# Linear attention with a gated FFN: the output projection takes the pair before last

**Profiler page.** The page is one execution under the profiler, slowest core; times in us unless marked ns, Lnnn a source line. Parts: engine busy times, 40 slices in busy tenths (PEclk is TensorE's granted clock), DMA queues, the critical chain, the costliest instruction groups (busy, mean ns, idle before and its releaser), DMA issues.

```text
span 1174.0 us, 38474 instructions
## 1 busy us (share of the span) xinstructions
PE 1079.8 (92%) x15187; PEld 754.6 (64%) x15187; DVE 853.8 (73%) x2082; ACT 723.6 (62%) x1342; POOL 620.5 (53%) x632
## 2 busy tenths in 40 slices
PE   5799999989999998999999999998999998999985
PEld 3566667666676666666666666665666666676654
DVE  5677787777777776787777778777777876777763
ACT  3566666665666665666666666665575655666652
POOL 4454554645555555555555555455465555555553
PEclk9699999999999999999999999999999999999996
DMA  4043422435233243422335333253433334233332
GB/s 126 17 65 49 84 56 56 85 50 78 52 77 64 57 79 49 85 56 57 84 49 85 53 79 61 53 85 52 77 61 80 57 56 78 51 76 56 62 69 44
DMA packets 273586, 76.52 MB, mean 65 GB/s; under 512 B 246784, under 2 KB 273024, under 8 KB 273408
## 3 DMA queue, kind: packets, MB, share of 16 engines
q1 hardware_dynamic: 273408, 74.06, 34.5%
HBM read 11.08 MB, written 4.19 MB: 13 GB/s over the span
## 4 chain that ended last, share of the span: by engine, by line
issue 36%; POOL 24%; PE 21%; DMA 11%; SPq 4%; ACT 2%; DVE 1%; POOLq 0%; ACTq 0%
POOL w_lo L382 12%; DMA oT_lo<-o_lo 11%; POOL o_lo L388 8%; SPq L311 3%; POOL hid_lo L393 3%; PE b_s L578 2%; ACT o_hi L804 2%; PE b_y L474 1%; PE b_q L474 1%; PE b_s L551 1%; PE b_k L476 1%; PE b_k L475 1%; PE b_q L476 1%; PE b_k L474 1%; PE b_q L475 1%
## 5 line engine op out<-in xcount | busy, mean ns | idle before, releaser
L388 POOL TENSOR_TENSOR o_lo<-o,o_hi 128x512 f16<-128x512 f32 x128 | 149.1, 1165 | 419.1 <-ACT o_hi L804 419.1
L382 POOL TENSOR_TENSOR w_lo<-weights,w_hi 128x512 f16<-128x512 f32 x256 | 292.5, 1164 | 1.2 <-ACT w_hi L791 1.2
L970 DVE SCALAR_TENSOR_TENSOR weights<-b_s,causal 128x512 f32<-128x512 f32 x256 | 177.0, 692 | 114.9 <-PE b_s L551 114.8
L760 ACT ACTIVATE q_sq<-b_q 128x512 f32<-128x512 f32 x128 | 76.6, 599 | 249.9 <-PE b_q L476 249.9
L791 ACT ACTIVATE w_hi<-weights 128x512 f16<-128x512 f32 x256 | 160.4, 627 | 53.7 <-DVE weights L970 53.7
L375 POOL TENSOR_TENSOR norm_inv<-norm_sq,minus_half 128x2 f32<-128x2 f32 x128 | 89.6, 700 | 77.4 <-DVE norm_sq L992 77.4
L578 PE MATMUL b_s<-v_hi,w_hi 128*128 128x66 f16 x1024 | 121.2, 195 | 2.4
L578 PE MATMUL b_s<-v_lo,w_hi 128*128 128x66 f16 x1024 | 120.4, 194 | 0.0
L578 PEld LDWEIGHTS b_s<-v_hi,w_hi 128*128 128x128 f16 x1024 | 95.4, 98 | 38.8 <-POOL w_lo L382 15.0
L578 PE MATMUL b_s<-v_hi,w_lo 128*128 128x66 f16 x1024 | 119.5, 194 | 0.0
L997 DVE SCALAR_TENSOR_TENSOR q_lo<-b_q,norm_inv,q_hi 128x512 f16<-128x512 f32 x128 | 96.1, 751 | 31.2 <-ACT q_hi L772 31.2
(11 more groups left out here) (193 smaller groups left out, 3118.0 us busy)
## 6 DMA issues: line engine op xcount, KB each, us to landing
x_in<-X SPq DMA_DIRECT2D x16, 256.0 KB, 4.5
x_res<-X SPq DMA_DIRECT2D x16, 256.0 KB, 3.6
out<-out_sb SPq DMA_DIRECT2D x16, 256.0 KB, 2.8
k_tok<-k_hi SPq DMA_TRANSPOSE x128, 2.4
k_tok<-k_lo SPq DMA_TRANSPOSE x128, 2.4
oT_hi<-o_hi SPq DMA_TRANSPOSE x128, 2.4
oT_lo<-o_lo SPq DMA_TRANSPOSE x128, 2.5
wv<-WvT SPq DMA_DIRECT2D x1, 512.0 KB, 3.8
```

Source lines behind the costliest of these rows:

```text
L382: pool.tensor_tensor(w_lo[:, h], weights[:, h], w_hi[:, h], ALU.subtract).then_inc(w_lo_ready[h], 1)
L388: pool.tensor_tensor(o_lo[:, :, :, :], o[:, :, :, :], o_hi[:, :, :, :], ALU.subtract)\
L970: dve.scalar_tensor_tensor(out=weights[:, h], in0=b_s[h][:, :].rearrange("p (c q) -> p c q", c=C), scalar=W_SCALE, in1=causal_all, op0=ALU ...
```

**Old kernel.**

| what | value |
|---|---|
| median of 3 runs | 1166.36 us (1166.3 to 1167.73) |
| profiled execution, its own time | 1175.7 us |
| its span in the trace | 1174.0 us |
| TensorE matmuls (PE) busy | 1079.8 us, 92% |
| TensorE weight loads (PEld) busy | 754.6 us, 64% |
| VectorE (DVE) busy | 853.8 us, 73% |
| ScalarE (ACT) busy | 723.6 us, 62% |
| GpSimd (POOL) busy | 620.5 us, 53% |
| mean granted TensorE clock | 0.98 of full speed |

**Task.**

```python
x = L0_attn_X                                   # (16, 512, 128)
xn = _layernorm(x, axis=-1)
# attention, 16 heads of 64, causal
q, k, v = (heads(Wq), heads(Wk), heads(Wv))     # from xn
q = q / max_over_tokens(norm(q));  k = k / max_over_tokens(norm(k))
num = cumsum(v) + einsum('bhnd,bhnde->bhne', q, cumsum(k[..., :, None] * v[..., None, :]))
den = arange(1, n + 1) + einsum('bhnd,bhnd->bhn', q, cumsum(k))
s = (num / den) @ Wo.T + bo
# feed-forward, dequantised weights, hidden size 384
g = _silu((_silu(xn @ wg.T) * (xn @ wu.T)) @ wd.T)
out = x + s * g
```

**Change tried.** The projection in pair u's slot takes pair u - 2 in place of u - 1. The four tiles on its way have two buffers each, chosen by u % 2, and the two semaphores of the turned copies are doubled likewise; the waits that protect the buffers look one pair further back. What depends on a batch's finished `b_y` moves by one pair: mixing, turning and adding the residual go from the second pair of the next batch (t = 1) to the third (t = 2), and the store and the loads of x behind them from t = 2 to t = 3. The chunk sums of the next batch's x (`sum_xn`, `copy_xc`, `split_xc`), which share the bank `b_t`, go from t = 2 to t = 1. At the end two projections are left to do.

```diff
-        o_hi = sb("o_hi", [P, C, 2, DH], F16)
-        o_lo = sb("o_lo", [P, C, 2, DH], F16)
-        oT_hi = sb("oT_hi", [P, C, P], F16)
-        oT_lo = sb("oT_lo", [P, C, P], F16)
+        o_hi = sb("o_hi", [P, 2, C, 2, DH], F16)
+        o_lo = sb("o_lo", [P, 2, C, 2, DH], F16)
+        oT_hi = sb("oT_hi", [P, 2, C, P], F16)
+        oT_lo = sb("oT_lo", [P, 2, C, P], F16)
...
             def turn_outputs(u):
-                if some(u):
-                    sp.wait_ge(y_part, u)
+                if some(u - 1):
+                    sp.wait_ge(y_part, u - 1)
                 sp.wait_ge(o_hi_ready, u + 1)
-                sp.dma_start(oT_hi[:, :, :], o_hi[:, :, :, :].rearrange("p c h e -> p (c h e)"), transpose=True)\
-                    .then_inc(oT_hi_in, 16)
+                sp.dma_start(oT_hi[:, u % 2], o_hi[:, u % 2].rearrange("p c h e -> p (c h e)"), transpose=True)\
+                    .then_inc(oT_hi_in[u % 2], 16)
...
-                    if t == 2:
+                    if t == 3:
                         if not first:
                             store(b - 1)
                             load_residual(b)
...
             def outputs_lo(u):
                 pool.wait_ge(o_hi_ready, u + 1)
-                if some(u):
-                    pool.wait_ge(oT_lo_in, 16 * u)
-                pool.tensor_tensor(o_lo[:, :, :, :], o[:, :, :, :], o_hi[:, :, :, :], ALU.subtract)\
+                if some(u - 1):
+                    pool.wait_ge(oT_lo_in[u % 2], 16 * (u // 2))
+                pool.tensor_tensor(o_lo[:, u % 2], o[:, :, :, :], o_hi[:, u % 2], ALU.subtract)\
                     .then_inc(o_lo_ready, 1)
...
-            def project_out(u, mixed_before):
+            def project_out(u):
                 t = u % NP
-                pe.wait_ge(oT_hi_in, 16 * (u + 1))
-                pe.wait_ge(oT_lo_in, 16 * (u + 1))
+                mixed_before = u // NP
+                pe.wait_ge(oT_hi_in[u % 2], 16 * (u // 2 + 1))
+                pe.wait_ge(oT_lo_in[u % 2], 16 * (u // 2 + 1))
...
-                    if t == 2 and not first:
+                    if t == 2 and not last:
+                        pe.wait_ge(xc_lo_ready, b + 2)
+                    if t == 3 and not first:
                         pe.wait_ge(out_ready, b)
-                    if t == 3 and not last:
-                        pe.wait_ge(xc_lo_ready, b + 2)
...
-                    if t == 1 and not first:
+                    if t == 1 and not last:
+                        sum_xn(b + 1)
+                    if t == 2 and not first:
                         turn_mixed(b - 1)
-                    if t == 2 and not last:
-                        sum_xn(b + 1)
...
-                    if not (first and t == 0):
-                        project_out(u - 1, b)
+                    if not (first and t < 2):
+                        project_out(u - 2)
                     attend_own(u, 1, half, pair)
...
-            project_out(NB * NP - 1, NB - 1)
+            project_out(NB * NP - 2)
+            project_out(NB * NP - 1)
...
             def copy_outputs(u):
                 act.wait_ge(o_ready, 2 * (u + 1))
-                if some(u):
-                    act.wait_ge(oT_hi_in, 16 * u)
-                    act.wait_ge(o_lo_ready, u)
+                if some(u - 1):
+                    act.wait_ge(oT_hi_in[u % 2], 16 * (u // 2))
+                    act.wait_ge(o_lo_ready, u - 1)
...
-                    if t == 2 and not last:
+                    if t == 1 and not last:
                         copy_xc(b + 1)
...
-                    if t == 1 and not first:
+                    if t == 2 and not first:
                         mix(b - 1)
...
-                    if t == 1 and not first:
+                    if t == 1 and not last:
+                        split_xc(b + 1)
+                    if t == 2 and not first:
                         add_residual(b - 1)
-                    if t == 2 and not last:
-                        split_xc(b + 1)
```

More of the change, by code:

```diff
@@ L257, in build @@
         o_lo_ready = sem("o_lo_ready")
-        oT_hi_in = sem("oT_hi_in")
-        oT_lo_in = sem("oT_lo_in")
+        oT_hi_in = [sem("oT_hi_in0"), sem("oT_hi_in1")]
+        oT_lo_in = [sem("oT_lo_in0"), sem("oT_lo_in1")]
         y_part = sem("y_part")
@@ L307, in turn_outputs @@
             def turn_outputs(u):
-                if some(u):
-                    sp.wait_ge(y_part, u)
+                if some(u - 1):
+                    sp.wait_ge(y_part, u - 1)
                 sp.wait_ge(o_hi_ready, u + 1)
-                sp.dma_start(oT_hi[:, :, :], o_hi[:, :, :, :].rearrange("p c h e -> p (c h e)"), transpose=True)\
-                    .then_inc(oT_hi_in, 16)
+                sp.dma_start(oT_hi[:, u % 2], o_hi[:, u % 2].rearrange("p c h e -> p (c h e)"), transpose=True)\
+                    .then_inc(oT_hi_in[u % 2], 16)
                 sp.wait_ge(o_lo_ready, u + 1)
-                sp.dma_start(oT_lo[:, :, :], o_lo[:, :, :, :].rearrange("p c h e -> p (c h e)"), transpose=True)\
-                    .then_inc(oT_lo_in, 16)
+                sp.dma_start(oT_lo[:, u % 2], o_lo[:, u % 2].rearrange("p c h e -> p (c h e)"), transpose=True)\
+                    .then_inc(oT_lo_in[u % 2], 16)
             load_x(0)
@@ L580, in attend_own @@
                 mm.then_inc(o_ps, 1)
-            def project_out(u, mixed_before):
+            def project_out(u):
                 t = u % NP
-                pe.wait_ge(oT_hi_in, 16 * (u + 1))
-                pe.wait_ge(oT_lo_in, 16 * (u + 1))
+                mixed_before = u // NP
+                pe.wait_ge(oT_hi_in[u % 2], 16 * (u // 2 + 1))
+                pe.wait_ge(oT_lo_in[u % 2], 16 * (u // 2 + 1))
                 if t == 0 and some(mixed_before):
                     pe.wait_ge(mixed_ready, mixed_before)
-                split_product(b_y[:, :], [w[:, t, :] for w in wo_p], (oT_hi[:, :, :], oT_lo[:, :, :]),
+                split_product(b_y[:, :], [w[:, t, :] for w in wo_p], (oT_hi[:, u % 2], oT_lo[:, u % 2]),
                               start=(t == 0), stop=(t == NP - 1)).then_inc(y_part, 1)
@@ L742, in body @@
                         scale_of_columns()
-                    if first and t == 1:
+                    if first and t == 2:
                         pe.wait_ge(wo_hi_ready, 1)
                         pe.wait_ge(wo_lo_ready, 1)
-                    if not (first and t == 0):
-                        project_out(u - 1, b)
+                    if not (first and t < 2):
+                        project_out(u - 2)
                     attend_own(u, 1, half, pair)
             batches(body)
-            project_out(NB * NP - 1, NB - 1)
+            project_out(NB * NP - 2)
+            project_out(NB * NP - 1)
             turn_mixed(NB - 1)
@@ L800, in copy_outputs @@
                 act.wait_ge(o_ready, 2 * (u + 1))
-                if some(u):
-                    act.wait_ge(oT_hi_in, 16 * u)
-                    act.wait_ge(o_lo_ready, u)
-                act.activation(o_hi[:, :, :, :], o[:, :, :, :], ACT.Copy).then_inc(o_hi_ready, 1)
+                if some(u - 1):
+                    act.wait_ge(oT_hi_in[u % 2], 16 * (u // 2))
+                    act.wait_ge(o_lo_ready, u - 1)
+                act.activation(o_hi[:, u % 2], o[:, :, :, :], ACT.Copy).then_inc(o_hi_ready, 1)
             def copy_xnT(b, bank):
```

**Predicted.** TensorE was taken to bound the kernel, busy 1079.8 of 1174.0 us. From 1166.4 us, 28 us of removed waits were subtracted and 2 us for moved mixing added: about 1140 us, range 1129 to 1159.

**After the run.** Change in run time: -2.7%.

The changed kernel takes 1134.16 us (1133.63 to 1136.22, 4 runs) against 1166.33 us before (1163.1 to 1167.73, 4 runs): a ratio of 0.9731, 95% interval 0.9708 to 0.9755, 32.2 us less.

What follows compares the result with a forecast made beforehand.

Steps and rivals of the forecast that it cites:

- all 38 waits go: TensorE before the output projection: using the low turned copy one pair later, about 9 us, removes all 38 waits, 34.3 us.
- 80 to 90% of them are kept, 28 us: TensorE: of the 34.3 us of waits for the low turned copy, 80 to 90% become gain, put at 28 us.
- The discount: Only 80 to 90% of 34.3 us counted; GpSimd's low half of head 1's weights then ends last before its product.
- two runs of 2.28 us: GpSimd's work on the lower half of the second head's weights: begins at 608.56, over at 610.84.
- the moved mixing costs 2 us: VectorE: mixing gate with projection moves from a batch's second to third pair, partly regained in the second; 2 us net.
- The bound of 10 us: VectorE, third pair: if none of the 0.69 us pass is hidden, 15 batches lose at most 10 us.
- the copy's route takes 3.79 us from issue to landing and is late by about 1 us: Low turn by DMA: issued at 607.38, landed 3.79 us later, projection at 611.30; landing late by about 1 us.
- The strongest way to the other side, 1174 us: The 34.3 us turn into waits for GpSimd and VectorE's 10 us stay: 1174 us; slower was given 0.05.

**Why the prediction was right, and where its steps were off.**

**The outcome.** Forecast were 1140 us, in a range of 1129 to 1159; measured 1134.16 against 1166.33, 32.2 us less where 26.4 were forecast. The main cause is that TensorE no longer stands still for the low turned copy of the outputs: those waits went from 34.3 us in 38 places to 4.6 us in one, and its waits of 2.2 us at the same matmul with no named releaser went too, together 31.9 us. These two traces are 39.5 us apart, since the profiled execution of before was a long one. A fairer pair is the kernel with the second buffers alone, which also waits 38 times and whose trace of 1166.8 us is near the median: against it the changed kernel's trace is 32.3 us shorter, 29.1 of TensorE's idle time and 3.2 of its matmuls' busy time. (It had the lower mean clock of the two, 0.984 against 0.987, which cost it some 3 us by the spans, an estimate.) With the kernel before altered only so that the projection does not need the low copy (same single buffers, same place of the projection, same DMAs) the time was 1133.85 us, the whole gain. With the second buffers alone and the projection where it was, the kernel took 1165.84 us.

**That all 38 waits go: right but for one.** The last projection of the program has no later pair to be put behind. Its wait was 5.3 us and is 4.6. It stood in the list of waits as the longest and should have been taken off the sum.

**That 80 to 90% of them are kept, 28 us: too low.** The discount was for GpSimd's low half of the weights of head 1, which ends close to its use (the forecast calls its two operations two runs of 2.28 us; they take 2.28 us together, and it counts them so). It held nothing back. The idle time of TensorE's weight loads ahead of that product did rise, from 15.0 us (55 times) to 21.5 us (70 times), but batches with few late landings lasted 67.4 to 67.5 us before and all of them last 67.3 to 67.8 now, so that rise cost nothing that can be seen. All the removable waits were kept, and a little more than their length, for which the forecast had no term: the first matmul of a projection adds 0.38 us to the chain behind a wait and 0.22 without one.

**That the moved mixing costs 2 us: it cost nothing.** It shifts time from one pair to the next. From one pair's high copy to the next one's, the second pair's slot was 8.74 us in undisturbed batches and is 8.44, the third's was 8.44 and is 8.73. The bound of 10 us was the right kind of bound, and the part gained back in the second pair was all of it.

**That the copy's route takes 3.79 us from issue to landing and is late by about 1 us: true of the row, not of the kernel.** The ordinary landing takes 2.5 us and comes before the projection. In 48 pairs of 128 it took 2.8 to 4.8 us, and 30.3 us of the waits were there. The row was taken from such a pair. The total of the waits came from the whole trace, so the forecast of the time did not suffer from it. In all 48 a packet of instruction fetch of 8 or 16 KB (the latter takes 1.12 us) was in flight with the turn, and in 2 to 4 of the 80 others. The Trainium skill, page DMA: Bandwidth & Descriptors, section Queues, rings and completion order, has each DMA engine finish a whole packet before it serves another queue. The trace agrees in kind, and the late landings, 1.35 us over the ordinary one in the mean, are later than one packet of 1.12 us explains. No run moved the fetches, so this cause of the late landings is not shown by experiment. The changed kernel has 48 late landings as well: they are hidden, not cured, since a projection now starts 7.3 to 9.6 us after its operand has landed in the middle 80% of the pairs.

**The strongest way to the other side, 1174 us, did not come.** It was that GpSimd would hold TensorE for as long as the DMA had, and that 10 us of VectorE's doubled work would stay; by its own terms, 1166.4 and 10, that is 1176. GpSimd starts from scores that TensorE itself makes earlier in the same pair, so when TensorE ran ahead, GpSimd did too: its work on the weights started 3.11 us after the high copy in the pair read before and 3.10 us in the one read after.

**How far the margin reaches.** With the low turn issued 1.31 us later by one more DMA ahead of it, the kernel before went from 1166.5 to 1344.35 us and the changed one to 1149.48. In the first, the waits at the projection and at the states grew by 111 us, and the matmuls took 47 us longer in all, about 43 of it by a lower granted clock (0.950 against 0.980 in the mean; an estimate from the spans). In the second, the projection waited once, at the end, as without the extra DMA (5.9 us against 4.6), and nearly all the rest was TensorE's states waiting for the turned keys, 13 waits of 14.3 us: the keys' turns stand behind the outputs' turns, the store and the loads in the same queue.

**What to carry to other kernels.**

Where an in-order engine waits a little for a DMA in some passes and not in others, look at the spread of landings before looking at the engine: a copy that arrives some tenths of a microsecond ahead of its use pays for every disturbance, and here one pass of distance, with one more buffer for the landed tile only, took them all away. Test it by making the consumer independent of the transfer while still doing the transfer; here that gave 1133.85 us and the change 1134.16. When work is put off by a pass, take off what the last pass can't hide, and check what stands behind the transfers in the queue of the engine that issues them.

**What the hardware showed that was not expected.**

- Late landings of data came together with packets of instruction fetch. The 122 packets of 16 KB are 0.7% of the DMA engines' time, and they or the smaller ones of 8 KB lay in the flight of every low turn that landed late, 1.35 us in the mean. Of the waits, 30.3 us were in those pairs.
- Waits can cost more than their own length. With 99 waits of 1.35 us in the mean at the projection, the same matmuls took 47 us longer in all, some 43 of it by the granted clock, an estimate. It fell to its half level, 1.2 GHz, for part of the stretches of 4 us in which waits of 2.30, 2.30 and 1.93 us had ended (0.74, 0.57 and 0.73 in the mean). The kernel before, with 38 waits of 0.9 us, had one such fall apart from its start and end, behind a wait of 1.67 us (0.71 and 0.86); of 11 waits between 532 and 897 us, the longest 1.9 us, none had one (1.00 over the whole stretch), so the length of one wait alone does not tell. The changed kernel had 1.00 from 60 to 1080 us. The Trainium skill, page TensorE: Matmul & The Clock Gate, section What's actually happening, describes the clock as held down by default and released by activity, with these two levels; the falls after TensorE stood still agree.

The fall in the kernel before (us, busy time and instructions by engine, then PEclk, DMA share, GB/s):

```profile
296.00:300.00 4.00, 2.33 (x22) 1.40 (x19) 1.14 (x4) 0.74 (x2) 1.91 (x2) 0.71 0.25 50
300.00:304.00 4.00, 3.89 (x40) 2.59 (x41) 3.19 (x15) 2.15 (x4) 0.75 (x1) 0.86 0.00 0
```
